# Token lists of the expert blocks: eleven of thirteen from one product of one-hots

### What does this kernel compute?

```python
x = x + xattn(layernorm(x), ctx)        # both sides quantised to 0..255
h = layernorm(x)                        # 512 tokens x 512
logits = h @ W_gate + b_gate            # 8 experts
_, top_idx = top_k(logits, 2)
y_all = relu(einsum('bsd,edh->bseh', h, W_e) + b_e)
x = x + take_along_axis(y_all, top_idx[..., None], axis=2).mean(axis=2)
```

### What does the change do?

The place of a token's two results in `y_rows` (block x 128 + slot) is now worked out ahead of the blocks instead of at the eighth. The block is its upper bits, the slot its lower seven. One instruction makes the one-hots of the slots (128x1024), two make the one-hots of the block times the token number (128x104), and eight matmuls into 13 columns give all lists at once. The first two blocks keep their own one-hots, and one copy reads the other eleven lists. The rows get a ring of five buffers instead of three. The extra blocks' experts come from a shorter chain of instructions, and `find_y` and the wait of each gather for its own list go.

```diff
-        xg = at("xg", [P, 3, D], F32, 128)
+        xg = at("xg", [P, RING, D], F32, 128)
...
+        oh_all = at("oh_all", [P, T, TOP_K, P], F16, 184)
...
+            pool.iota(jump_ci[:, :], pattern=[[-P, FIXED]], base=(FIXED - 1) * P, channel_multiplier=0)
+            pool.iota(slot0_i[:, :], pattern=[[1, P]], base=0, channel_multiplier=0)
...
+            pool.tensor_copy(jump_c[:, :], jump_ci[:, :])
+            pool.tensor_copy(slot0[:, :], slot0_i[:, :])
+            pool.tensor_copy(tok_no[:, :], tok_i[:, :])
...
             def gather(i):
-                pool.wait_ge(idx_done, i + 1)
+                pool.wait_ge(idx_done, min(i, 2) + 1)
                 if i == 0:
                     pool.wait_ge(st_xn, 16 * T)
-                if i >= 3:
-                    pool.wait_ge(xT_ready, i - 2)
-                pool.indirect_dma_start(out=xg[:, i % 3, :], out_offset=None, in_=xn_rows[:, :],
+                if i >= RING:
+                    pool.wait_ge(xT_ready, i - RING + 1)
+                pool.indirect_dma_start(out=xg[:, i % RING, :], out_offset=None, in_=xn_rows[:, :],
                                         in_offset=bass.IndirectOffsetOnAxis(ap=idx[:, i:i + 1], axis=0),
-                                        bounds_check=N - 1).then_inc(ld_g[i % 3], 16)
+                                        bounds_check=N - 1).then_inc(ld_g[i % RING], 16)
 
             def gather_y(t, c):
                 pool.indirect_dma_start(out=y_sb[c][:, t, :], out_offset=None, in_=y_rows[:, :],
...
             split_lo(0, range(KC))
             for i in range(NBLK):
                 gather(i)
-                if i == FIXED + 2:
+                if i == FIXED + 3:
                     for t in range(T):
                         term_of_z2(t)
             pool.wait_ge(y_idx_done, 1)
...
-                if n >= 2:
-                    dve.wait_ge(idx_ready, n - 1)
-                dve.tensor_tensor(oh[:, n % 2, :, :], slots(), rank_of_e.to_broadcast([P, T, P]),
+                dve.tensor_tensor(oh[:, n, :, :], slots(), rank_of_e.to_broadcast([P, T, P]),
                                   ALU.is_equal).then_inc(oh_done, 1)
-
...
             def read_idx(n):
                 dve.wait_ge(idx_ready, n + 1)
...
             dve.wait_ge(rank_ready, 1)
             hot(0, ps_rank[:, :, 1:2])
-            dve.tensor_copy(rank_sb[:, 0:T, :], ps_rank).then_inc(rank_read, 1)
+            dve.tensor_copy(rank_sb[:, :, :], ps_rank).then_inc(rank_read, 1)
             dve.wait_ge(rank_read, 1)
-            hot(1, rank_sb[:, 0:T, 2:3])
+            hot(1, rank_sb[:, :, 2:3])
             dve.wait_ge(rank_ready, 2)
-            dve.tensor_copy(rank_sb[:, T, :], ps_count).then_inc(count_read, 1)
-            dve.wait_ge(count_read, 1)
-            read_idx(0)
-            dve.tensor_scalar(weight[:, :, :], chose_b[:, :, :], 1.0 / TOP_K, None, ALU.mult).then_inc(weight_done, 1)
-
-            def hot_fixed(n):
-                hot(n, rank_sb[:, 0:T, n + 1:n + 2])
-
-            hot_fixed(2)
-            read_idx(1)
-            split_lo(1, 0)
-            read_idx(2)
-            hot_fixed(3)
-            dve.wait_ge(ld_b, 32)
-            add_bias(0, 0, ps_first, 0)
-            split_lo(1, 1)
-            add_bias(1, 1, ps_first, 0)
-
-            n_all = rank_sb[:, T, 1:1 + FIXED]
-            C = slice(4, 4 + FIXED)
             link(dve.tensor_scalar(more[:, 0, C], n_all, float(P), None, ALU.is_gt))
             link(dve.scalar_tensor_tensor(out=more[:, 1, C], in0=n_all, scalar=2.0 * P, in1=more[:, 0, C],
                                           op0=ALU.is_gt, op1=ALU.add))
...
+            dve.scalar_tensor_tensor(out=more[:, 0, C], in0=n_all, scalar=3.0 * P, in1=more[:, 1, C],
+                                     op0=ALU.is_gt, op1=ALU.add).then_inc(count_read, 1)
+            read_idx(0)
+            dve.wait_ge(count_read, 1)
+            link(dve.tensor_tensor(more[:, 2, C], back(0, 1), back(0, 2), ALU.add))
+            link(dve.tensor_tensor(more[:, 3, C], back(2, 0), back(2, 2), ALU.add))
+            link(dve.tensor_tensor(more[:, 1, C], back(3, 0), back(2, 4), ALU.add))
+            dve.tensor_tensor(y_of[:, 1, :, :], rank_sb[:, :, 1:1 + FIXED], row_c[:, :, :], ALU.add)
+            link(dve.scalar_tensor_tensor(out=jump[:, :], in0=more[:, 1, C], scalar=float(P), in1=jump_c[:, :],
+                                          op0=ALU.mult, op1=ALU.add))
+            link(dve.scalar_tensor_tensor(out=y_of[:, 0, :, :], in0=rank_sb[:, :, 1:1 + FIXED], scalar=P - FAR,
+                                          in1=per_expert(jump[:, :], T), op0=ALU.is_ge, op1=ALU.mult))
+            link(dve.tensor_tensor(y_of[:, 2, :, :], y_of[:, 0, :, :], y_of[:, 1, :, :], ALU.add))
+            for c in range(TOP_K):
+                last = dve.tensor_tensor(y_pick[:, :, c, :], y_of[:, 2, :, :], pick[:, :, c, 1:1 + FIXED], ALU.mult)
+            link(last)
+            link(dve.tensor_reduce(y_sum[:, :, :], y_pick[:, :, :, :], axis=AX.X, op=ALU.add))
+            dve.tensor_scalar(y_idx[:, :, :], y_sum[:, :, :], float(ZERO_ROW), None, ALU.add).then_inc(y_idx_done, 1)
+            read_idx(1)
+            dve.wait_ge(y_idx_done, 1)
+            dve.tensor_scalar(y_block[:, :, :], y_idx[:, :, :], 7, None, ALU.logical_shift_right)
+            link(dve.tensor_scalar(y_slot[:, :, :], y_idx[:, :, :], P - 1, None, ALU.bitwise_and))
+            dve.tensor_tensor(oh_all[:, :, :, :],
+                              slot0[:, :].rearrange("p (a b s) -> p a b s", a=1, b=1).to_broadcast([P, T, TOP_K, P]),
+                              y_slot[:, :, :].rearrange("p t (c a) -> p t c a", a=1).to_broadcast([P, T, TOP_K, P]),
+                              ALU.is_equal)
+            link(dve.tensor_tensor(col_is[:, :, :, :],
+                                   slot0[:, 0:NBLK].rearrange("p (a b s) -> p a b s", a=1, b=1)
+                                   .to_broadcast([P, T, TOP_K, NBLK]),
+                                   y_block[:, :, :].rearrange("p t (c a) -> p t c a", a=1)
+                                   .to_broadcast([P, T, TOP_K, NBLK]), ALU.is_equal))
+            dve.tensor_tensor(col_tok[:, :, :, :], col_is[:, :, :, :],
+                              tok_no[:, :].rearrange("p (t a b) -> p t a b", a=1, b=1)
+                              .to_broadcast([P, T, TOP_K, NBLK]), ALU.mult).then_inc(oh_all_done, 1)
+            dve.tensor_scalar(weight[:, :, :], chose_b[:, :, :], 1.0 / TOP_K, None, ALU.mult).then_inc(weight_done, 1)
+            dve.wait_ge(ld_b, 32)
+            add_bias(0, 0, ps_first, 0)
+            dve.wait_ge(all_ready, 1)
+            dve.tensor_copy(idx[:, 2:NBLK], ps_all[:, 2:NBLK]).then_inc(idx_done, 1)
+            split_lo(1, 0)
+            add_bias(1, 1, ps_first, 0)
             rows_lo(0)
-            hot_fixed(4)
+            split_lo(1, 1)
             split_lo(2, 0)
             rows_lo(1)
             split_lo(2, 1)
-            read_idx(4)
-            hot_fixed(5)
-
...
             def find_extras():
...
+                link(dve.tensor_tensor(upto[:, :], more[:, 0, C], more[:, 1, C], ALU.add))
+                link(dve.tensor_tensor(past[:, :, :], extra_no[:, :, :], per_expert(upto[:, :], EXTRA), ALU.is_ge))
+                link(dve.tensor_reduce(sums[:, :], past[:, :, :], axis=AX.X, op=ALU.add))
+                link(dve.tensor_scalar(e_of[:, :], sums[:, :], 1.0, float(FIXED), ALU.add, ALU.min))
+                dve.tensor_tensor(row_of[:, FIXED:NBLK], e_of[:, :], row_no[:, :].to_broadcast([P, EXTRA]), ALU.is_equal)
+                dve.tensor_copy(e_reg[:, :], e_of[:, :]).then_inc(e_done, 1)
 
...
-                if i == 1:
-                    read_idx(FIXED - 1)
-                if 3 <= i < 3 + EXTRA:
-                    read_idx(FIXED + i - 3)
-                if 2 <= i < 2 + EXTRA:
-                    hot_extra(FIXED + i - 2)
...
-                if i == FIXED + 1:
-                    find_y()
...
-                if n >= 2:
-                    pe.wait_ge(idx_done, n - 1)
                 for t in range(T):
-                    mm = pe.matmul(ps_idx(n), oh[:, n % 2, t, :], tok_h[:, t:t + 1],
-                                   start=(t == 0), stop=(t == T - 1))
+                    mm = pe.matmul(ps_idx(n), oh[:, n, t, :], tok_h[:, t:t + 1], start=(t == 0), stop=(t == T - 1))
                 mm.then_inc(idx_ready, 1)
 
+            def index_all():
+                pe.wait_ge(oh_all_done, 1)
+                pe.wait_ge(idx_done, 1)
+                for t in range(T):
+                    for c in range(TOP_K):
+                        mm = pe.matmul(ps_all, oh_all[:, t, c, :], col_tok[:, t, c, :],
+                                       start=(t == 0 and c == 0), stop=(t == T - 1 and c == TOP_K - 1))
+                mm.then_inc(all_ready, 1)
+
             def turn_rows(i):
-                pe.wait_ge(ld_g[i % 3], 16 * (i // 3 + 1))
+                pe.wait_ge(ld_g[i % RING], 16 * (i // RING + 1))
```

(93 more changed lines are left out.)

### Where does the old version spend its time?

How to read it: one execution, slowest core, us unless ns; L and a number is a source line. 1 busy time by engine, 2 the same in 40 slices (tenths; PEclk the granted TensorE clock), 3 DMA queues, 4 the chain that set the end, 5 groups by cost and what they waited for, 6 DMA issues and landing times.

```text
span 122.9 us, 1736 instructions
## 1 busy us (share of the span) xinstructions
PE 97.5 (79%) x529; PEld 70.9 (58%) x529; DVE 78.3 (64%) x179; ACT 53.9 (44%) x81; POOL 50.6 (41%) x74
## 2 busy tenths in 40 slices
PE   5970299999999948999899089999997999998000
PEld 1420145587976726778576067777775888887000
DVE  0349979397479967999799222398862320256982
ACT  2206943896899503777535042135331311224100
POOL 7851985599000463054009305844050000488600
PEclk9998559999999999999999755999999999999955
DMA  2789999999997065145220820644535222056685
GB/s 44 212 300 402 388 351 386 387 388 385 388 389 269 5 168 117 67 126 196 101 83 3 188 68 5 169 126 135 123 117 189 88 85 85 11 168 184 197 263 201
DMA packets 11946, 23.23 MB, mean 189 GB/s; under 512 B 1873, under 2 KB 2129, under 8 KB 11938
## 3 DMA queue, kind: packets, MB, share of 16 engines
q1 hardware_dynamic: 9442, 17.60, 39.4%
q0 software_dynamic: 1680, 5.51, 17.4%
q10 hardware_dynamic: 816, 0.02, 0.4%
HBM read 17.62 MB, written 5.51 MB: 188 GB/s over the span
## 4 chain that ended last, share of the span: by engine, by line
DMA 27%; DVE 26%; PE 19%; issue 10%; ACT 6%; POOL 5%; POOLq 2%; DVEq 1%; SPq 1%; ACTq 0%
DMA xg<-xn_rows,idx 12%; PE ps_f L987 10%; DVE w_lo L636 8%; DMA x_sb<-in_x_dram 5%; DMA xn_rows<-dev 4%; DMA y_sb<-y_rows,y_idx 4%; DVE xT_lo L641 3%; POOL y_sb L403 3%; PE ps_tr L951 3%; ACT dev L532 2%; POOL x_sb L378 2%; DVE oh L626 2%; DMA y_rows<-r_sb 2%; POOLq L58 2%; ACT xT_hi L481 1%
## 5 line engine op out<-in xcount | busy, mean ns | idle before, releaser
L398 POOL DMA_INDIRECT xg<-xn_rows,idx x13 | 17.7, 1358 | 41.4 <-DVE idx L632 38.1
L641 DVE TENSOR_TENSOR xT_lo<-ps_tr,xT_hi 128x512 fp32r<-128x512 f32 x13 | 9.0, 690 | 14.8 <-ACT xT_hi L481 14.7
L481 ACT ACTIVATE xT_hi<-ps_tr 128x512 fp32r<-128x512 f32 x13 | 7.8, 599 | 20.8 <-PE ps_tr L951 20.8
L636 DVE TENSOR_TENSOR w_lo<-w_raw,w_hi 128x1024 fp32r<-128x1024 f32 x14 | 16.7, 1218 | 0.0
L987 PE MATMUL ps_f<-w_hi,xT_lo 128*128 (+1 forms) x52 | 16.1, 434 | 0.3 <-DVE xT_lo L641 0.3
L474 ACT ACTIVATE w_hi<-w_raw 128x1024 fp32r<-128x1024 f32 x16 | 16.2, 1047 | 0.0
L987 PE MATMUL ps_f<-w_lo,xT_hi 128*128 (+1 forms) x52 | 15.7, 426 | 0.0
L488 ACT ACTIVATE r_sb<-ps_f 128x512 f32<-128x512 f32 x13 | 7.8, 600 | 16.4 <-PE ps_f L987 16.4
L403 POOL DMA_INDIRECT y_sb<-y_rows,y_idx x8 | 8.6, 1073 | 15.5 <-PE ps_cols L964 13.4
L987 PE MATMUL ps_f<-w_hi,xT_hi 128*128 (+1 forms) x52 | 14.0, 391 | 0.0
L951 PE MATMUL ps_tr<-ident,xg 128*128 128x128 f32 x52 | 8.5, 289 | 6.5 <-DMA xg<-xn_rows,idx 6.4
(11 more groups left out here) (177 smaller groups left out, 182.0 us busy)
## 6 DMA issues: line engine op xcount, KB each, us to landing
w_raw<-in_L_ffn_W_e_dram SPq DMA_DIRECT2D x8, 1024.0 KB, 14.7
y_rows<-r_sb SPq DMA_DIRECT2D x13, 256.0 KB, 2.0
ctx_sb<-in_ctx_dram SPq DMA_DIRECT2D x8, 256.0 KB, 7.2
x_sb<-in_x_dram SPq DMA_DIRECT2D x4, 256.0 KB, 4.9
xn_rows<-dev SPq DMA_DIRECT2D x4, 256.0 KB, 4.6
out_dram<-x_sb SPq DMA_DIRECT2D x3, 256.0 KB, 3.1
bias<-in_L_ffn_b_e_dram SPq DMA_DIRECT2D x2, 256.0 KB, 9.3
out_dram<-x_sb SPq DMA_DIRECT2D x2, 128.0 KB, 1.8
```

Of the source, the lines that this page charges most:

```text
L398: pool.indirect_dma_start(out=xg[:, i % 3, :], out_offset=None, in_=xn_rows[:, :], in_offset=bass.IndirectOffsetOnAxis(ap=idx[:, i:i + 1], ...
L481: nc.scalar.activation(xT_hi[:, i % 2, :, :], ps_tr[i % 2][:, :].rearrange("p (k m) -> p k m", k=KC), ACT.Copy).then_inc(xT_hi_done, 1)
L636: dve.tensor_tensor(w_lo[:, e, KHALF[half], :], w_raw[:, e, KHALF[half], :], w_hi[:, e, KHALF[half], :].bitcast(F32), ALU.subtract).then_i ...
L641: dve.tensor_tensor(xT_lo[:, i % 2, :, :], ps_tr[i % 2][:, :].rearrange("p (k m) -> p k m", k=KC), xT_hi[:, i % 2, :, :].bitcast(F32), ALU ...
```

### What were the times without the change?

| what | value |
|---|---|
| median of 3 runs | 124.98 us (124.74 to 125.64) |
| the profiled execution: its time, its span | 124.65 us, 122.9 us |
| TensorE busy | 97.5 us, 79% |
| VectorE busy | 78.3 us, 64% |
| ScalarE busy | 53.9 us, 44% |
| GpSimd busy | 50.6 us, 41% |
| mean granted TensorE clock | 0.921 of full speed |
| gathers of rows: GpSimd busy, each | 17.7 us, 1358 ns |
| chain of waits: DMA, VectorE, TensorE, issue | 27%, 26%, 19%, 10% of the span |

### What was predicted before the run?

TensorE should be the limit where the change acts: ten blocks fall from 44.25 to 34.4 us, 9.85 saved, plus some 0.4 for index products. With 0.4 added ahead, 125.0 - 10.2 + 0.4 = 115.2 us, range 113.7 to 118.8.

### Did it help?

New time over old: 0.915, so faster.

The median fell from 125.31 us (four runs, 124.74 to 127.31) to 114.79 us (four runs, 114.04 to 116.53); the ratio is 0.915 (95% interval 0.906 to 0.925). Some executions of these kernels are about 2 us longer than the others of the same kernel; the ratio leaves them out, and the profiled execution of the changed kernel, 116.53 us with a span of 114.6 us, is one of them.

What follows compares the result with a forecast made beforehand.

Steps and rivals of the forecast that it cites:

- The wait at block 6 and the clock behind it go: TensorE's 3.82 us wait for block 6's rows and the lower-clock stretch behind it vanish, part of 9.85 us over ten blocks.
- The list came late, and the gather took 6.45 us to land: At block 6, VectorE gave the list late among its splits and the gather landed in 6.45 us, making TensorE wait 3.82.
- Index products go: Index products leave most TensorE blocks: part of the 9.85 us, plus some 0.4 us for the first three blocks.
- A ring of five lets gathers run four blocks ahead: With lists of blocks 2 to 12 ready before block 0, five buffers let gathers run four blocks ahead; within the 9.85 us.
- The forecast slower way: Closer-packed gathers beside VectorE's splits land in 6.45 us; three or four 3 us waits return: 127 us; slower 0.03.
- VectorE loses about 0.7 us of one-hot for each block: In the blocks, VectorE starts the weights' splits later but is spared about 0.7 us of one-hot per block.
- 3.44 us a block, 34.4 for ten: An undisturbed TensorE block takes 3.44 us, so the ten blocks that took 44.25 us should take 34.4.
- Added ahead of the blocks: 0.4 us net, one-hots ready at 43.1, a wait of 1.3 us: Before block 0: twenty short VectorE instructions and a 1.22 us one-hot; TensorE waits 1.3 us, at most 0.5 counting.
- The tail moves with the last block: After the blocks, last relu, store, gathers of y and adds hang on the last block and move up with it.

### Why was the prediction right, and what it had too small?

The change took 10.5 us off, 125.31 to 114.79, and 115.2 was forecast, within 113.7 to 118.8. The main cause is the one that was named: the token list of block 6 came late and its gather landed slowly, so TensorE waited 3.82 us for the rows and then ran at half clock. With the lists all early but this one gather started so late again that TensorE waited 3.81 us, the kernel took 120.88 us, and its 13 expert blocks together 6.4 us more, more than half of what the change brought. The number came out because the forecast took each block at the 3.44 us of an undisturbed one, and so didn't have to share the gain out between its causes. The shares were not all foreseen.

- *The wait at block 6 and the clock behind it go.* Right. The added wait gave 3.81 us and a granted clock of 0.50, the lower of the two levels (1.2 of 2.4 GHz), against 3.82 us and 0.51 in the kernel before. The clock cost some 2.6 us on top of the wait. The Trainium skill, "TensorE: Matmul & The Clock Gate", section "Wait — 56ns, not 53.3ns?", gives 426.7 ns from start to start of 512-column matmuls cold, 215.7 ns warm; the trace agrees roughly, with four of them in 1.85 us behind the added wait and in 0.92 at full clock.
- *The list came late, and the gather took 6.45 us to land.* Both were needed for the wait of 3.82 us. The added wait got there by a later start and a landing of 4.06 us; in the kernel before the gather started 2.4 us earlier within its block and took 2.4 us longer to land. With that start and a landing of 4.06 us the wait would have been 1.4 us by estimate. Lists that are there early cover either case: with three row buffers the gather of block 6 started 8.9 us ahead of its transposes, more than 6.45. The slow landing was not put back by itself.
- *Index products go.* Right, 0.2 us each. Nine spare ones put back in the blocks added 1.8 us to them, and the kernel took 116.20 us.
- *A ring of five lets gathers run four blocks ahead.* True, but it isn't needed: with three row buffers the changed kernel's blocks take 44.4 us, and five in the kernel before gave a ratio of 0.999. The forecast slower way, gathers that land as late as 6.45 us, didn't come: the latest in the changed kernel landed in 5.1.
- *VectorE loses about 0.7 us of one-hot for each block.* This step was too small, and stood in no sum. With the one-hots, their register reads and copies put back, results unused and lists early, the kernel took 117.50 us, and the blocks 3.25 us more. VectorE's round for a block then took up to 4.85 us where TensorE needs 3.44, as long as the weights' splits lasted. Some 1.4 us of two such rounds came of GpSimd's additions beside them, which in the kernel before ran later, so 3.25 us is likely more than the one-hots cost there. In the kernel before their load also lay partly behind the wait at block 6, during which VectorE was idle for 4.79 us and caught up. The three prices, 6.4, 1.8 and 3.25 us, therefore don't add up: they make 11.5 us, where the blocks' length fell by 10.65, from 55.09 to 44.44. The shorter chain of instructions for the extra blocks' experts, 1.0 us of VectorE instead of 2.0, was part of the change and wasn't priced.
- *3.44 us a block, 34.4 for ten.* The ten took 34.0 us, as the last has no transposes in it, so all 13 became 10.65 us shorter where 10.25 was forecast.
- *Added ahead of the blocks: 0.4 us net, one-hots ready at 43.1, a wait of 1.3 us.* They were ready at 42.8, and the wait was 0.96 us. Block 0's rows set its start, as forecast. The blocks began at 47.58 in the changed kernel's profile and at 46.94 with three row buffers, against 46.81 before: 0.8 and 0.1 us later.
- *Not foreseen:* in the changed kernel's profile the clock fell in block 0 as well, behind waits of 0.96, 1.58 and 0.47 us, at a price of 1.6 us (5.15 against 3.52 us). It did so in one of six profiles of the changed kernel and its variants; with waits of 0.96, 1.38 and 0.47 us it didn't. What decides it stays open.
- *The tail moves with the last block.* Right: 21.0 us before and after.

### What carries over to other kernels?

A list that steers a transfer belongs at the head of the engine that makes it, not between that engine's other work: whatever stands in the queue ahead of it is added to the time that the transfer takes. Price work taken off a second engine too, by its round per block against the bound engine's round; it may be hidden behind the very wait that the change removes. And when a wait is enough for the clock to fall, look for the slower matmuls behind it, here 2.6 us on 3.8. A deeper ring is worth its space only where its wait, not the list's, ends last. When an experiment puts a wait back, compare how it comes about and not only its length.

### What did the runs show of the hardware?

GpSimd's four additions of `rr` to `x_sb` (L404) took 4.73 us in the changed kernel, where VectorE's splits, with two inputs in SBUF, ran beside the first 2.2 us of them. They took 2.71 us with three row buffers instead of five, where no split ran beside them, and 5.93 us with the one-hots put back on VectorE. The splits pay too: the pair at 62.64 took 2.84 us, others 2.35. GpSimd's timeline and VectorE's, in the changed kernel:

```profile
63.26 4.73 POOL L404 TENSOR_SCALAR x_sb<-x_sb,rr 128x512 f32<-128x512 f32 x4
```

```profile
59.66 2.35 DVE L648 TENSOR_TENSOR w_lo<-w_raw,w_hi 128x1024 fp32r<-128x1024 f32 x2
...
62.64 2.84 DVE L648 TENSOR_TENSOR w_lo<-w_raw,w_hi 128x1024 fp32r<-128x1024 f32 x2
```

The Trainium skill, "SBUF — State Buffer", section "Who interferes with whom", says that a VectorE instruction with two SBUF inputs contends with a GpSimd instruction that reads SBUF, as the second input comes through a shared read interface. These traces agree: 4.73 against 2.71 us, 2.84 against 2.35.

GpSimd's part of a gather also varied, 1.01 to 3.04 us. In the eight profiles it took 1.01 to 1.06 us wherever VectorE was idle beside it, and each part of 1.3 us or more ran beside splits or one-hots. The longest, 3.04 us, was that of block 6 in the kernel before, so the splits may have lengthened the very gather that TensorE waited for; no run isolates that.
